# A GpSimd gather loop that waits, before every second group of eight, for the group just issued

## The chip, the cores and the metric

The kernel runs on one core of one Trainium2 chip. The metric is the device time of one execution in microseconds (us), lower is better. Three timed runs of the kernel before gave 5600.55, 5603.81 and 5605.70 us; their median, 5603.81 us, is the number to compare with.

## The reference, cut to what matters

The reference is a stack of four graph layers over 3125 nodes of 64 features and 100000 edges sorted by destination. The changed stage is the third layer, an edge-weighted mean:

```python
h = jnp.maximum(_layernorm(x, axis=-1), 0.0)
# h is (3125, 64), e (edge_attr_64) is (100000, 64), src and dst are (100000,)
msg = h[src] * e
summed = jax.ops.segment_sum(msg, dst, num_segments=n_nodes)
cnt = jax.ops.segment_sum(jnp.ones((msg.shape[0],), msg.dtype), dst, num_segments=n_nodes)
h_N = summed / jnp.maximum(cnt, 1.0)[:, None]
x = x + jnp.concatenate([h, h_N], axis=1) @ W.T + b
```

The layers before it (an attention layer and two mean layers) give x and h; the layer behind it is an attention layer over the same edges. Every layer needs the full result of the one ahead.

## The kernel before, in words

The 100000 edges are cut into 782 tiles of 128 edges, one edge to a partition. `tile_sum` (the third layer) treats the tiles in batches of eight: 97 batches of eight and one of six, numbered b = 0 to 97. Buffers for rows and for edge attributes form a ring of 12 batches (RING).

Each engine has its own program, and semaphores set the order between them:

- GpSimd (POOL), L1133 to L1144: for each tile one indirect DMA (L1142) that fetches, for each of 128 partitions, the 64-feature row of the edge's source node out of `hidden_rows` in device memory. Each gather of batch b adds 16 to the semaphore `rows_in[b % 12]` when it has landed. From b = 12 on GpSimd first waits at L1139 until TensorE has finished b - 8 rounds of sums, since the ring slot is used again.
- SyncE (SP), L1116 to L1131: loads the edge attributes of a batch (L1128, 256 KB each), the first 12 at once and then one whenever VectorE has finished the multiplication of the batch 12 earlier. On the way it does some loads and stores for the fourth layer (`windows3.load` at b = 12, `windows3.fill` at b = 48).
- VectorE (DVE), L1146 to L1184: builds the one-hot matrix of each round of eight steps (`one_hot`, L1153, 128x1000), waits for the eight gathers and the attributes of a batch and multiplies them (`messages`, L1159, 128x512), and adds eight partial sums out of PSUM (`accumulate`, L1169, 125x64 each). In rounds 16, 20 and 24 it also does preparatory work for the fourth layer (`windows3`).
- TensorE (PE), L1186 to L1205: eight matmuls of a round (L1203), one-hot times rows, which sum the edges of one node window. There are 101 rounds of eight steps for the 98 batches.

The wait of VectorE for the rows of batch b is written out as base + 16 x 8 x (b // 12) + 16 x (tiles of b), so it passes when all gathers of that batch have landed. When the last sums are added, all engines meet at the end of the stage and the next block, `finish_mean` (L1303 onward), begins.

The fourth layer, `attend3`, gathers 782 tiles too (L1738, rows of 73 numbers out of `table3`), into a ring of 320 tiles. It is not touched by the change, but it has a wait of the same kind: ahead of each eight gathers GpSimd waits at L1737 until the eight before them have landed. From tile 320 on there is ahead of that wait a second one, for sums of TensorE:

```python
if t >= RING3 and t % 8 == 0:
    pool.wait_ge(sums_ready, (t + 7 - RING3 + NW - 1) // STEPS + 1)
if t and t % U == 0:
    pool.wait_ge(*landed(t // U - 1))
```

Of the kernel before, what the change touches and what calls it, by code (L numbers as in the profile page):

```python
# [32 lines left out]
U = 8  # L33
# [20 lines left out]
LAST = E - (TILES - 1) * TILE  # L54
TB = (TILES + TILE - 1) // TILE
RING = 12
PACK = 16
BLK = 128
J = 16
NW = W * BLK // J  # L60
STEPS3 = TILES + NW - 1
KJ = -(-STEPS3 // PACK) * PACK
STEPS = 4
# [18 lines left out]
STEPS2 = TILES + W - 1  # L82
KT = -(-STEPS2 // PACK) * PACK

# [1004 lines left out]
def tile_sum(nc, m, tag, edge_attr):  # L1089
# [3 lines left out]
    with ExitStack() as stack:  # L1093
        s = Scope(nc, stack, tag, m.shared)
        rows = s.sb("rows", [TILE, RING, U, F])
        attr = s.sb("attr", [TILE, RING, U, F])
        hot = [s.sb(f"hot{i}", [TILE, U, P]) for i in range(4)]
        sum_ps = [s.ps(f"sum_ps{i}") for i in range(4)]
        hot_ready, msg_ready, sums_ready, acc_ready, zeroed = (
            s.sem(n) for n in ("hot_ready", "msg_ready", "sums_ready", "acc_ready", "zeroed"))  # L1100
        attr_in = s.sems("attr_in", RING)
        rows_in = m.rows_in
# [3 lines left out]
        def tiles_of(b):  # L1106
            return min(U, TILES - U * b)
# [4 lines left out]
        def finished(b):  # L1112

            return b - RING + 4

        @block.sync  # L1116
        def _(sp):
            for b in range(batches):
                if b == RING:
                    windows3.load(sp)  # L1120
                if b == 4 * RING:
                    windows3.fill(sp)
                if b >= RING:
                    sp.wait_ge(msg_ready, b - RING + 1)
                n = tiles_of(b)
                whole = n if b + 1 < batches else n - 1
                first = b * U * TILE
                sp.dma_start(attr[:, b % RING, 0:whole, :], edge_attr[first:first + whole * TILE, :].rearrange(  # L1128
                    "(t e) f -> e t f", e=TILE)).then_inc(attr_in[b % RING], 16)
                if whole < n:  # L1130
                    sp.dma_start(attr[0:LAST, b % RING, whole, :], edge_attr[E - LAST:E, :]).then_inc(attr_in[b % RING], 16)  # L1131

        @block.gpsimd  # L1133
        def _(pool):
            nc.gpsimd.memset(m.acc[:, :, 0:F], 0.0).then_inc(zeroed, 1)
            windows3.gpsimd(pool)
            for b in range(batches):
                if b >= RING:
                    pool.wait_ge(sums_ready, finished(b))  # L1139
                for t in range(tiles_of(b)):  # L1140
                    k = U * b + t
                    pool.indirect_dma_start(rows[:, b % RING, t, :], None, m.hidden_rows[:, :],  # L1142
                                            bass.IndirectOffsetOnAxis(ap=m.tile_src[:, k:k + 1], axis=0)
                                            ).then_inc(rows_in[b % RING], 16)  # L1144
# [212 lines left out]
class Windows3:  # L1357
# [4 lines left out]
    def __init__(self, nc, s, m):  # L1362
# [9 lines left out]
        self.tile_f, self.window_f = s.sb("w3_tile_f", [TILE, KJ]), s.sb("w3_window_f", [TILE, KJ])  # L1372
        self.weights = s.sb("w3_weights", [1, PACK])
        self.starts = s.sb("w3_starts", [TILE, 2, TB, 2])
# [965 lines left out]
```

## Time and profile before

| | |
|---|---|
| median of three runs | 5603.81 us |
| profiled execution, its own time | 5594.23 us |
| span of the profiled execution | 5592.5 us |
| mean granted TensorE clock, share of full speed | 0.738 |
| VectorE busy | 3538.5 us (63%) |
| TensorE busy | 3327.7 us (60%) |
| GpSimd busy | 2264.4 us (40%) |
| third layer, from its first gather to its last | 2792.7 to 3843.6 us |

The times of the rows are from one profiled execution and count from the start of its span. "Busy" is the time in which an engine executes; the idle time ahead of an instruction is put down to what released it. The shares of the whole span are averages over stages with different limits, so a stage has to be read by itself.

### The profile page before, as it was taken

How to read it: one execution, taken by the hardware profiler on the slowest of the kernel's cores; microseconds unless marked ns; L12 is line 12 of the kernel's file. 1: busy time of each engine (PE TensorE's matmuls, PEld its weight loads, DVE VectorE, ACT ScalarE, POOL GpSimd, SP SyncE). 2: the span in 40 equal slices, each digit the busy share in tenths (PEclk: the TensorE clock that was granted, in tenths of full speed). 3: DMA queues.
4: the chain of work that ended last, by engine and by line, in shares of the span. 5: the costliest groups of instructions: out<-in, count | busy, mean ns of one | idle time of the engine just before them, and what ended most of it. 6: DMA issues, size and time to landing. Idle time of an engine off the chain costs nothing. (4 is left out here: it accounts for less than half of the span.)

```text
span 5592.5 us, 59061 instructions
## 1 busy us (share of the span) xinstructions
PE 3327.7 (60%) x14332; PEld 2159.5 (39%) x14332; DVE 3538.5 (63%) x6569; ACT 2179.9 (39%) x3989; POOL 2264.4 (40%) x2086
## 2 busy tenths in 40 slices
PE   5666669998999999888734333334023242342664
PEld 3555534444444444345433333334013232332652
DVE  5999989999999999820135333334135454554876
ACT  4999968887887888700000000000001011111300
POOL 0000013333333333300077777773666666666300
PEclk8999989999999999989856555555555555555556
DMA  2555554444444444398532422210312111111011
GB/s 71 162 162 162 162 144 115 115 114 112 116 120 105 115 114 113 82 212 187 115 66 47 91 53 49 50 41 19 38 28 37 31 36 31 30 36 30 8 42 32
DMA packets 546254, 474.36 MB, mean 85 GB/s; under 512 B 185773, under 2 KB 439736, under 8 KB 545085
## 3 DMA queue, kind: packets, MB, share of 16 engines
q1 hardware_dynamic: 493723, 416.13, 29.6%
q0 software_dynamic: 52288, 55.34, 5.7%
q8 instruction: 109, 1.79, 0.1%
q14 instruction: 134, 1.10, 0.1%
HBM read 351.39 MB, written 119.84 MB: 84 GB/s over the span
## 5 line engine op out<-in xcount | busy, mean ns | idle before, releaser
L814 PE MATMUL l_sum_ps<-arena,sums 125*65 125x500 f32 (+1 forms) x2600 | 1138.1, 576 | 9.9 <-ACT arena L775 4.8
L1738 POOL DMA_INDIRECT l_rows<-table,tile_src x782 | 791.9, 1013 | 412.6 <-issue 209.9
L1142 POOL DMA_INDIRECT l_rows<-hidden_rows,tile_src x782 | 813.7, 1041 | 238.3 <-issue 238.3
L693 POOL COPY arena<-arena 125x750 f32<-125x750 f32 (+1 forms) x400 | 542.6, 1360 | 890.9 <-PE l_count_ps L803 856.5
L759 ACT ACTIVATE arena<-arena,far_left 125x750 f32<-125x750 f32 (+1 forms) x800 | 713.3, 939 | 281.0 <-DVE arena L712 281.0
L712 DVE SCALAR_TENSOR_TENSOR arena<-arena,far_past 125x750 f32<-125x750 f32 (+1 forms) x800 | 803.0, 1044 | 16.1 <-DMA arena<-score_rows 16.1
L723 DVE SCALAR_TENSOR_TENSOR arena<-arena,l_count_ps 125x750 f32<-125x750 f32 (+1 forms) x800 | 734.9, 959 | 95.7 <-ACT arena L764 48.8
L1203 PE MATMUL l_sum_ps<-l_rows,l_hot 128*125 x1612 | 359.8, 414 | 679.2 <-issue 612.5
L1203 PEld LDWEIGHTS l_sum_ps<-l_rows,l_hot 128*125 128x125 f32 x1612 | 341.3, 322 | 698.1 <-issue 697.3
L764 ACT ACTIVATE arena<-arena 125x1500 f32<-125x1500 f32 (+1 forms) x400 | 596.1, 1491 | 0.0
L506 PE MATMUL l0tab_count_ps<-l0tab_pair_hot,l0tab_src_hot 125*125 125x325 bf16 x2592 | 427.6, 307 | 224.9 <-issue 199.4
L814 PEld LDWEIGHTS l_sum_ps<-arena,sums 125*65 125x65 f32 x2600 | 351.2, 140 | 537.0 <-issue 536.7
L1932 PE MATMUL l_sum_ps<-l_rows,l_hot 128*128 x1962 | 478.0, 424 | 78.4 <-DVE l_hot L1843 43.1
L1932 PEld LDWEIGHTS l_sum_ps<-l_rows,l_hot 128*128 128x128 f32 x1962 | 436.1, 328 | 119.2 <-issue 116.3
L803 PEld LDWEIGHTS l_count_ps<-ident,arena 125*125 125x125 f32 x2500 | 312.9, 191 | 395.5 <-issue 337.7
L506 PEld LDWEIGHTS l0tab_count_ps<-l0tab_pair_hot,l0tab_src_hot 125*125 125x125 bf16 x2592 | 330.4, 137 | 322.3 <-issue 302.2
L803 PE MATMUL l_count_ps<-ident,arena 125*125 125x125 f32 x2500 | 370.1, 286 | 132.9 <-POOL arena L693 57.6
L1242 ACT ACTIVATE l_end_dense_sb<-l_end_ps_t 128x500 f32<-128x500 f32 (+1 forms) x7 | 3.6, 542 | 1100.4 <-PE l_end_ps_t L1228 1100.4
L470 DVE TENSOR_SCALAR l0tab_pair_hot<-code_iota,fine_pair_code 125x650 bf16<-125x650 f16 x1296 | 420.4, 398 | 1.0 <-PE l0tab_count_ps L506 1.0
L1159 DVE TENSOR_TENSOR l_rows<-l_rows,l_attr 128x512 f32<-128x512 f32 x98 | 69.7, 711 | 540.6 <-DMA l_rows<-hidden_rows,tile_src 540.6
L485 ACT ACTIVATE arena<-node_iota,fine_src_code 125x125 f32<-125x125 f32 x1296 | 405.8, 384 | 0.0
L1896 PE MATMUL l_far_ps<-ident,l_rows 128*64 128x128 f32 (+1 forms) x104 | 24.7, 417 | 616.1 <-DMA l_rows<-table,tile_src 616.1
(440 smaller groups left out, 3383.4 us busy)
## 6 DMA issues: line engine op xcount, KB each, us to landing
arena<-counts SPq DMA_DIRECT2D x300, 328.1 KB
counts<-arena SPq DMA_DIRECT2D x324, 284.4 KB
arena<-counts SPq DMA_DIRECT2D x17, 2843.8 KB
arena<-counts SPq DMA_DIRECT2D x100, 382.8 KB
l_attr<-edge_attr_in SPq DMA_DIRECT2D x97, 256.0 KB, 3.0
arena<-score_rows SPq DMA_DIRECT2D x24, 732.4 KB
l_rows<-hidden_rows,tile_src POOLq DMA_INDIRECT x782, 2.5
l_rows<-table,tile_src POOLq DMA_INDIRECT x782, 2.5
```

The source lines that it names most:

```text
L506: last = nc.tensor.matmul(self.ps[b][0:P, c, 0:CW // 2], self.src_hot[b][:, t, :], self.pair_hot[b][:, t, c * (CW // 2):(c + 1) * (CW // 2 ...
L693: g.tensor_copy(laid[k % 2][:, 0:n * P].rearrange("p (b v d) -> p b v d", b=n, d=D), raw[k % RAWS][:, 0:n * P].rearrange("p (v b d) -> p b ...
L712: last = v.scalar_tensor_tensor(scores(k)[:, i, :], rows[:, 1, i, :], m.far_past[:, w, h:h + 1], rows[:, 0, i, :], ALU.add, ALU.max)
L723: last = v.scalar_tensor_tensor(here, here, LOWEST, over(count_ps[0:P, c, 0:hi - lo].unsqueeze(1), (P, PAIR, hi - lo)), ALU.max, ALU.mult)
L759: last = nc.scalar.activation(here, here, ACT.Relu, scale=-1.0, bias=m.far_left[:, w, h:h + 1])
L764: nc.scalar.activation(scores(k), scores(k), ACT.Exp, scale=-1.0).then_inc(raised, 1)
L803: last = nc.tensor.transpose(count_ps[0:P, i // per, o:o + P], laid[k % 2][:, i * P:(i + 1) * P], m.ident[0:P, 0:P])
L814: last = nc.tensor.matmul(sum_ps[0:F + 1, c, 0:hi - lo], h_one[:, w, :], z[k % ZS][:, lo:hi], start=(w == 0), stop=(w == W - 1))
L1142: pool.indirect_dma_start(rows[:, b % RING, t, :], None, m.hidden_rows[:, :], bass.IndirectOffsetOnAxis(ap=m.tile_src[:, k:k + 1], axis=0) ...
L1203: last = nc.tensor.matmul(sum_ps[r % 4][0:P, j * F:(j + 1) * F], hot[r % 4][:, j, :], flat[:, bass.ds(place, 1), :].rearrange("p a f -> p ...
L1738: pool.indirect_dma_start(rows[:, t % RING3, :], None, m.table3[:, :], bass.IndirectOffsetOnAxis(ap=m.tile_src[:, t:t + 1], axis=0)).then_ ...
L1932: last = nc.tensor.matmul(sum_ps[g % 4][:, i * (F + 1):(i + 1) * (F + 1)], hot[g % 3][:, i, :, :].rearrange("p h j -> p (h j)"), rows[:, b ...
```

## The change

GpSimd gets one more wait, at b = 2, 4, ..., 96: ahead of the first gather of such a batch it waits until the eight gathers of batch b - 1, which it has just issued, have landed. That is 48 waits; from b = 12 on, 43 of them stand behind the wait for the sums. No other engine's program is changed.

```diff
 RING = 12
+REST = 2
 PACK = 16
...
             for b in range(batches):
                 if b >= RING:
                     pool.wait_ge(sums_ready, finished(b))
+                if b and b % REST == 0:
+                    pool.wait_ge(rows_in[(b - 1) % RING], m.rows_base[(b - 1) % RING] + 16 * U * ((b - 1) // RING + 1))
                 for t in range(tiles_of(b)):
                     k = U * b + t
                     pool.indirect_dma_start(rows[:, b % RING, t, :], None, m.hidden_rows[:, :],
```

## Rows read from the trace of the kernel before

**Rows 1.** The page's costliest groups: lines of the stage (busy, mean ns | idle before, releaser).

```profile
L1142 POOL DMA_INDIRECT l_rows<-hidden_rows,tile_src x782 | 813.7, 1041 | 238.3 <-issue 238.3
L1203 PE MATMUL l_sum_ps<-l_rows,l_hot 128*125 x1612 | 359.8, 414 | 679.2 <-issue 612.5
L1159 DVE TENSOR_TENSOR l_rows<-l_rows,l_attr 128x512 f32<-128x512 f32 x98 | 69.7, 711 | 540.6 <-DMA l_rows<-hidden_rows,tile_src 540.6
```

**Rows 2.** Stage: window, length, busy PE, PEld, DVE, ACT, POOL, clock, DMA share, GB/s.

```profile
2789.00:3867.00 1078.00, 389.28 (x1674) 353.48 (x1674) 387.24 (x1082) 0.00 (x0) 817.08 (x788) 0.52 0.26 54
```

**Rows 3.** Waits (us in total, times, longest), stage; below the dots SyncE's queue.

```profile
DVE l_rows L1159 <- DMA l_rows<-hidden_rows,tile_src: 540.6, 87, 16.4
...
SPq L1128 <- DVE l_rows L1159: 845.7, 84, 25.7
```

**Rows 4.** The gathers of L1142 by themselves: durations, starts, time to landing.

```profile
L1142 POOL DMA_INDIRECT l_rows<-hidden_rows,tile_src x782: 947/952/1961, 2792.7 to 3843.6; - x196
...
DMA to landing us min/median/max: 2.3/2.5/3.8
```

**Rows 5.** Timeline around one batch in the stage's middle: start, us, engine, operation [idle].

```profile
3309.62 0.95 POOL L1142 DMA_INDIRECT l_rows<-hidden_rows,tile_src  x1 [0.30 <-issue]
3310.88 0.95 POOL L1142 DMA_INDIRECT l_rows<-hidden_rows,tile_src  x1 [0.30 <-issue]
3312.02 0.69 DVE L1159 TENSOR_TENSOR l_rows<-l_rows,l_attr 128x512 f32<-128x512 f32 x1 [6.03 <-DMA l_rows<-hidden_rows,tile_src]
3312.14 1.40 POOL L1142 DMA_INDIRECT l_rows<-hidden_rows,tile_src  x1 [0.30 <-issue]
3312.63 1.30 DVE L1169 TENSOR_TENSOR sums<-sums,l_sum_ps 125x64 f32 x4
...
3313.84 0.95 POOL L1142 DMA_INDIRECT l_rows<-hidden_rows,tile_src  x1 [0.30 <-issue]
...
3326.69 1.19 DVE L1153 TENSOR_TENSOR l_hot<-tile_rel,node_row 128x1000 f32<-128x1000 f32 x1
3326.92 1.79 POOL L1142 DMA_INDIRECT l_rows<-hidden_rows,tile_src  x1 [0.30 <-issue]
...
3333.95 0.69 DVE L1159 TENSOR_TENSOR l_rows<-l_rows,l_attr 128x512 f32<-128x512 f32 x1 [6.07 <-DMA l_rows<-hidden_rows,tile_src]
...
3337.40 1.19 DVE L1153 TENSOR_TENSOR l_hot<-tile_rel,node_row 128x1000 f32<-128x1000 f32 x1
```

**Rows 6.** GpSimd's waits in the fourth layer, 3962 to 4456 us, tiles below 320.

```profile
POOL l_rows L1738 <- DMA l_rows<-table,tile_src: 70.4, 38, 2.8
```

**Rows 7.** GpSimd's waits in the fourth layer, 4456 to 5186 us, tiles from 320 on.

```profile
POOL l_rows L1738 <- DMA l_rows<-table,tile_src: 113.5, 50, 2.6
POOL l_rows L1738 <- PE l_sum_ps L1932: 18.8, 8, 3.0
```

**Rows 8.** Timeline, GpSimd: the fourth layer's waits at tiles 312 and 320.

```profile
4443.60 0.95 POOL L1738 DMA_INDIRECT l_rows<-table,tile_src  x1 [0.31 <-issue]
4446.39 0.95 POOL L1738 DMA_INDIRECT l_rows<-table,tile_src  x1 [1.83 <-DMA l_rows<-table,tile_src]
...
4455.17 0.95 POOL L1738 DMA_INDIRECT l_rows<-table,tile_src  x1 [0.30 <-issue]
4458.38 0.95 POOL L1738 DMA_INDIRECT l_rows<-table,tile_src  x1 [2.25 <-DMA l_rows<-table,tile_src]
```

**Rows 9.** Timeline: the stage's last gather, what follows it, and the next block.

```profile
3843.56 0.95 POOL L1142 DMA_INDIRECT l_rows<-hidden_rows,tile_src  x1 [0.30 <-issue]
3846.72 0.69 DVE L1159 TENSOR_TENSOR l_rows<-l_rows,l_attr 128x512 f32<-128x512 f32 x1 [4.29 <-DMA l_rows<-hidden_rows,tile_src]
...
3867.48 0.18 DVE L1303 TENSOR_SCALAR l_end_inv<-degree 125x25 f32<-125x25 f32 x1 [0.86 <-PEq L139]
```

**Rows 10.** Attribute loads of L1128: time to landing.

```profile
L1128 SPq DMA_DIRECT2D l_attr<-edge_attr_in x98: 367/368/1386, 2789.1 to 3720.2; - x98
...
DMA to landing us min/median/max: 2.8/3.0/5.4
```

## The prediction, made before the changed kernel was run

> **What bounds the kernel now.** The chain of waits that the page follows back from the end covers only the last few per cent of the span and never reaches the third layer, so the stage is read by itself. First the costliest groups: VectorE waits 540.6 us ahead of its multiplication, and what ends that wait is a landed gather; TensorE is idle 679.2 us; GpSimd's 782 gathers are preceded by idle time of one kind only, 238.3 / 782 = 0.305 us each, released by nothing but the issue itself [rows 1]. Then the busy times in the stage: of 1078 us VectorE works 387 and TensorE 389, GpSimd's instructions 817; the DMA engines are busy a quarter of the time [rows 2]. GpSimd is therefore the pacemaker: it issues gather behind gather, without a wait. 782 gathers of 1.041 us with 0.305 us between them are 1052 us, and from the first start to the last the trace has 1051 [rows 1, 4]. VectorE waits for rows 87 times out of 98; in the other 11 it is late itself, from the work that it does for the fourth layer [rows 3]. SyncE's attribute loads wait for VectorE (845.7 us), and are 12 batches ahead [rows 3]. What lengthens GpSimd's loop lengthens the stage, as long as no other engine becomes the bound, and each batch has about 10.8 us in which VectorE and TensorE work 4 us.
>
> The timeline shows one more thing. A gather takes 0.952 us at the median but 1.041 in the mean [rows 1, 4]: 0.089 us more, 0.71 us per batch of eight. That excess has a place. The gather that starts at 3312.14 while VectorE's L1159 runs takes 1.40; L1159 ends at 3312.71, and the gather's extra 0.45 reaches to 3312.59. The one at 3326.92, inside L1153 (3326.69 to 3327.88), takes 1.79, and its extra 0.84 reaches to 3327.76 [rows 5]. So a gather that begins inside one of these two instructions is held until 0.12 us before that instruction's end. The 0.95 us gathers of the same rows began outside them, also the one (3313.84) that follows on L1169, whose second operand comes out of PSUM. Which gathers are hit depends only on where they fall against VectorE, and the change moves just that.
>
> **The wait itself.** At b = 2, 4, ..., 96 GpSimd stops until the eighth gather of b - 1 has landed. Without the wait the next gather begins 0.952 + 0.305 = 1.26 us after the eighth; its rows land 2.5 us after its start [rows 4], and VectorE, which waits for the same count, begins 2.40 us after (3309.62 to 3312.02) [rows 5]. So the wait is never met on arrival. The stage shows no such pause, but the fourth layer does: there GpSimd waits for the eight gathers just issued, ahead of each eight. Its price comes in two sizes. Below tile 320, where the landing wait is the only one, the idle time is 70.4 / 38 = 1.85 us [rows 6]; from tile 320 on, where a wait for TensorE's sums stands ahead of it, 113.5 / 50 = 2.27 us [rows 7]. The step falls exactly at tile 320 (1.83 at tile 312, 2.25 at tile 320) [rows 8], so I put it down to the second wait. The changed loop has the same two forms in the same order: 5 rests (b = 2 to 10) have the landing wait alone, 43 (b = 12 to 96) have the wait for the sums ahead of it. Against the usual 0.305 us a rest adds 1.85 - 0.305 = 1.545 us, or 2.27 - 0.305 = 1.965 us. By themselves the waits come to 5 x 1.545 + 43 x 1.965 = 7.7 + 84.5 = 92.2 us.
>
> By the Trainium skill (DMA: Bandwidth & Descriptors, Anatomy of one DMA — SWDGE (gpsimd) path) a DMA issued from GpSimd takes about 2.0 us plus its bytes over 436 GB/s, most of it the receipt of the write, which an issuer that doesn't wait never pays; for 32 KB that is, as an estimate, 2.08 us. Rows 4 have 2.5 us, and the row decides; with the page's figure each rest would be 0.4 us shorter and the sum below about 19 us smaller.
>
> **What the rest gives back.** Count from the start of the eighth gather (0). VectorE's L1159 begins at 2.40 and holds gathers that begin before 2.40 + 0.69 - 0.12 = 2.97. L1153 begins 3.45 us after L1159 (3333.95 to 3337.40) [rows 5], at 5.85, and holds those that begin up to 6.92. With both waits GpSimd resumes at 0.95 + 2.27 = 3.22, and its gathers begin at 3.22, 4.48, 5.73 and 6.99: all four miss. The last does so by only 0.07 us, so I keep 0.05 us of the usual 0.71. Such a rest costs 1.965 - 0.71 + 0.05 = 1.305 us. With the single wait it resumes at 2.80, loses 0.17 to L1159, and its gather at 6.73 loses 0.19 to L1153: 1.545 - 0.71 + 0.36 = 1.195 us. The batch behind each rested one keeps its 0.71: its phase is set again by the next eighth gather. Where VectorE is late (11 batches, so some 6 rests) there is no such phase and nothing comes back: 1.965 us.
>
> Sum: 37 x 1.305 = 48.3, 6 x 1.965 = 11.8, 5 x 1.195 = 6.0, together 66.1 us.
>
> **What hides nothing of it, and what else moves.** Behind the waiting instruction stand only the gathers of the batch itself and all after it. VectorE waits for them, TensorE for VectorE. Rows landed early are no cover, since VectorE already takes each batch on landing. SyncE's attribute loads follow VectorE's multiplication and shift with it; they land in 3.0 us [rows 10] and stay 12 batches ahead. The wait for the sums was met before and is met the more so. After the last gather the stage needs 24 us of sums as before, and the next block starts behind the meeting of all engines (3867.48) [rows 9], so the delay passes whole to the end. The stage's clock is low already (0.52) [rows 2], and TensorE isn't the bound.
>
> The profiled execution took 5594.2 us (span 5592.5): 5660.3 after. The median of the runs lies 9.6 us above that execution, so for the median I take 5603.8 + 66.1 = 5669.9, that is 5670 us.
>
> **Rivals.**
> - *No relief.* The pauses cost what they cost in the fourth layer, and the loss to VectorE stays at 0.71 per batch, because a small shift puts the gathers back under L1153 (0.07 us is the margin). 92.2 us, 5696. For it: the thin margin. Against it: restart and L1159 hang on the same landing, so their distance should repeat.
> - *Slow landing.* A gather with nothing behind it lands later: the stage's last one begins at 3843.56 and VectorE at 3846.72, 3.16 us instead of 2.40 [rows 9]. 48 x 0.76 = 36 more, 5706. Against it: the fourth layer's waits have nothing behind them either and restart after 2.79 and 3.23 us [rows 8].
> - *Cheap pause.* The second wait's 0.42 us belongs to something else in the fourth layer, and the relief is full: 48 x (1.83 - 0.305 - 0.71) = 39, 5643.
> - *Nothing happens.* The count asked for is met on arrival (a count too low by one batch would do it), or another engine hides the pause: 5604. Against it: the count is the one for which VectorE waits 540.6 us [rows 3].
> - *Faster.* The pause locks GpSimd and VectorE into a phase in which the gathers of both batches of a pair miss L1159 and L1153. The relief is then 2 x 0.71 = 1.42 us a pair, and if GpSimd restarts as promptly as VectorE, at 2.40 instead of 1.26, the pause costs 1.14: 48 x -0.28 = -13, 5590. It decides once the pause adds less than 1.42 us; rows 6 and 7 have 1.545 and 1.965, and the second batch of a pair has no reason to change phase.
>
> **How the numbers follow.** Forecast 0.62, no relief 0.17, slow landing 0.08, cheap pause 0.08, nothing 0.03, faster 0.02. Runs of this kernel scatter by some 5 us, so 0.2% (11 us) is about what can be told from no change: slower 0.95, same 0.03, faster 0.02. The range takes in the case without relief with the scatter, and nearly reaches the cheap pause: 5645 to 5703.
>
> **What would show it.** In the changed kernel's trace GpSimd has 48 idle times released by `l_rows` landing, near 1.85 us (5) and 2.27 us (43), about 107 us in all; the mean of a gather falls from 1.041 to about 1.01 us, and the batches behind a rest open with gathers of 0.95 us through their fourth; the stage lasts about 1117 us from its first gather to its last; the fourth layer is unchanged. The prediction is wrong if the 43 pauses differ from 2.27 by over 0.5 us, if the mean of a gather doesn't fall or falls by twice as much, or if the stage grows by less than 40 or more than 100 us.

## The result, and the profile after

Seven runs of the changed kernel gave a median of 5688.26 us (5673.61 to 5693.84), eight of the kernel before 5605.37 us (5592.92 to 5609.45). The ratio is 1.0144, with a 95% interval of 1.0131 to 1.0157: the change costs about 83 us. The forecast was 5670 us, 66 us slower, with a range up to 5703. All times compared are those of executions in the fast state; one execution of the kernel before, among those beside e5 to e8, was in the slow one at 16240 us and is left out.

The profiled execution took 5680.52 us (span 5678.8), 86.3 us more than that of before. The costliest groups of the page, the lines that answer to [rows 1] (L1142 is now L1145, L1159 is L1162):

```profile
L1145 POOL DMA_INDIRECT l_rows<-hidden_rows,tile_src x782 | 790.3, 1011 | 339.8 <-issue 227.1
L1206 PE MATMUL l_sum_ps<-l_rows,l_hot 128*125 x1612 | 359.7, 414 | 757.9 <-issue 688.8
L1162 DVE TENSOR_TENSOR l_rows<-l_rows,l_attr 128x512 f32<-128x512 f32 x98 | 68.5, 699 | 620.6 <-DMA l_rows<-hidden_rows,tile_src 620.6
```

The gathers by themselves, the answer to [rows 4] (the last line doesn't hold every gather: the late ones further down are seen in the waits only):

```profile
L1145 POOL DMA_INDIRECT l_rows<-hidden_rows,tile_src x782: 946/952/1941, 2800.3 to 3929.3; - x196
  issue: 227.1, 735
  DMA l_rows<-hidden_rows,tile_src: 112.6, 47
DMA to landing us min/median/max: 2.3/2.5/3.9
```

From its first gather to its last the stage now takes 3929.3 - 2800.3 = 1129.0 us, against 1050.9. These 78.1 us are two terms, both to be read off the first line of the page above and its partner in [rows 1]. GpSimd's idle time grew from 238.3 to 339.8 us: +101.5. Its busy time fell from 813.7 to 790.3 us: -23.4. The waiting took 101 us, and 23 of them came back because gathers were held less. Behind the last gather the two traces agree (5678.8 - 3929.3 = 1749.5 us against 1748.9). The other 7.6 us of the profiled difference lie ahead of the stage, where the first gather starts at 2800.3 instead of 2792.7.

Two batches of the changed kernel's timeline (start, us, engine, operation, idle time before it):

```profile
3314.37 0.95 POOL L1145 DMA_INDIRECT l_rows<-hidden_rows,tile_src  x1 [0.30 <-issue]
3316.78 0.69 DVE L1162 TENSOR_TENSOR l_rows<-l_rows,l_attr 128x512 f32<-128x512 f32 x1 [6.05 <-DMA l_rows<-hidden_rows,tile_src]
...
3317.50 0.95 POOL L1145 DMA_INDIRECT l_rows<-hidden_rows,tile_src  x1 [2.17 <-DMA l_rows<-hidden_rows,tile_src]
...
3320.24 1.19 DVE L1156 TENSOR_TENSOR l_hot<-tile_rel,node_row 128x1000 f32<-128x1000 f32 x1
3321.26 1.00 POOL L1145 DMA_INDIRECT l_rows<-hidden_rows,tile_src  x1 [0.30 <-issue]
...
3332.33 1.19 DVE L1156 TENSOR_TENSOR l_hot<-tile_rel,node_row 128x1000 f32<-128x1000 f32 x1
...
3332.61 1.74 POOL L1145 DMA_INDIRECT l_rows<-hidden_rows,tile_src  x1 [0.31 <-issue]
```

The eighth gather starts at 3314.37, VectorE at 3316.78, 2.41 us later; GpSimd restarts at 3317.50, 3.13 us later and behind VectorE's L1162. Its fourth gather (3321.26) falls into the end of L1156 and is held 0.05 us: this is the rested batch as forecast. In the batch behind it, without a rest, the gather at 3332.61 falls into the beginning of L1156 and is held 0.79 us, as before the change.

One pause was not forecast. The longest waits of GpSimd in the changed kernel, and the stretch around the longest (first SyncE's queue, then the two engines):

```profile
POOL l_rows L1145 <- issue: 227.1, 735, 2.5
POOL l_rows L1145 <- DMA l_rows<-hidden_rows,tile_src: 112.6, 47, 13.0
```

(The 48th rest, at b = 66, stands in the first of the two lines, with its 2.5 us.)

```profile
3216.48 0.60 SPq L1420 DMA_DIRECT2D firsts<-l_w_blank  x1
...
3225.86 1.10 SPq L1426 DMA_DIRECT2D found_rows<-l_w_last_i  x1
...
3235.05 0.95 POOL L1145 DMA_INDIRECT l_rows<-hidden_rows,tile_src  x1 [0.30 <-issue]
...
3247.77 0.29 SPq L1429 DMA_DIRECT2D found_index<-found_rows  x1
3248.27 0.69 DVE L1162 TENSOR_TENSOR l_rows<-l_rows,l_attr 128x512 f32<-128x512 f32 x1 [10.52 <-DMA l_rows<-hidden_rows,tile_src]
...
3248.98 0.95 POOL L1145 DMA_INDIRECT l_rows<-hidden_rows,tile_src  x1 [12.98 <-DMA l_rows<-hidden_rows,tile_src]
```

At 3216.48 SyncE issues a store of 6.3 MB for the fourth layer (`firsts`, L1420), and further small ones follow; the last of them, `found_rows` (L1426), writes 3200 numbers of 4 bytes, each to a place of its own. Two stretches (window, length, busy PE, PEld, DVE, ACT, POOL, clock, DMA share, GB/s; the share adds up packet times and can pass 1):

```profile
3218.00:3235.00 17.00, 3.37 (x16) 3.21 (x16) 3.35 (x9) 0.00 (x0) 12.79 (x14) 0.50 1.04 402
3236.00:3247.00 11.00, 1.94 (x8) 1.76 (x8) 1.55 (x3) 0.00 (x0) 0.00 (x1) 0.50 0.77 14
```

The gather issued at 3235.05 lands 13 us later, and the rest at b = 38 waits for it: 12.98 us instead of 2.2. The packets in the trace tell the two stores apart. Those of the large one (2944 bytes) are through at 3236.1. Until then a packet of the gathers took 0.085 us as usual, though with the engines full the rows came late: VectorE began 6.8 us after the eighth gather of b = 36 instead of 2.4. From 3234 on the store of 4-byte pieces runs, and in the 10 us behind 3236.1 a packet of the gathers took 0.97 us in the mean. So 12 of the 13 us lie behind the last packet of the 6.3 MB, beside and behind the 4-byte store. `found_rows` has landed just before 3247.77, where SyncE goes on, and VectorE begins at 3248.27. No run leaves out either store, so how much each adds is not shown.

The kernel before has the same late landing (its large store is through at 3203.6), and there only VectorE waits for it while GpSimd issues on:

```profile
3217.09 0.69 DVE L1159 TENSOR_TENSOR l_rows<-l_rows,l_attr 128x512 f32<-128x512 f32 x1 [12.74 <-DMA l_rows<-hidden_rows,tile_src]
...
3221.66 0.68 DVE L1159 TENSOR_TENSOR l_rows<-l_rows,l_attr 128x512 f32<-128x512 f32 x1
...
3226.84 0.68 DVE L1159 TENSOR_TENSOR l_rows<-l_rows,l_attr 128x512 f32<-128x512 f32 x1
```

The next multiplications follow 4.6 and 5.2 us apart instead of 10.8: the batches issued meanwhile are worked off from the ring, and nothing is lost.

### The profile page after: what moved, and what is told of

The parts are those of the page before. It is cut to its first block and busy times, and to the rows that moved or that the text cites. A ratio compares the mean times of both kernels' runs of the same rounds, so it can differ in the third digit from the quotient of the medians.

```text
span 5678.8 us, 59104 instructions
## 1 busy us (share of the span) xinstructions
PE 3335.2 (59%) x14332; PEld 2164.3 (38%) x14332; DVE 3537.4 (62%) x6569; ACT 2179.8 (38%) x3989; POOL 2237.8 (39%) x2086
## 5 line engine op out<-in xcount | busy, mean ns | idle before, releaser
L1145 POOL DMA_INDIRECT l_rows<-hidden_rows,tile_src x782 | 790.3, 1011 | 339.8 <-issue 227.1
L1935 PE MATMUL l_sum_ps<-l_rows,l_hot 128*128 x1962 | 478.5, 424 | 78.1 <-DVE l_hot L1846 42.0
L1162 DVE TENSOR_TENSOR l_rows<-l_rows,l_attr 128x512 f32<-128x512 f32 x98 | 68.5, 699 | 620.6 <-DMA l_rows<-hidden_rows,tile_src 620.6
```

What stands on the lines that cost most here:

```text
L1935: last = nc.tensor.matmul(sum_ps[g % 4][:, i * (F + 1):(i + 1) * (F + 1)], hot[g % 3][:, i, :, :].rearrange("p h j -> p (h j)"), rows[:, b ...
```

## The experiments

Every experiment is judged by the two terms of the stage. In this table they are worked out from the gather's line of each page against the kernel that it is compared with; "whole" is the difference of the medians.

| kernel, against | idle | busy | stage | whole |
|---|---|---|---|---|
| changed, before | +101.5 | -23.4 | +78.1 | +82.9 |
| e11 (changed again), before | +100.6 | -22.7 | +77.9 | +73.3 |
| e1 no rest at 38 and 40, before | +83.6 | -24.0 | +59.5 | +57.1 |
| e2 rest at every batch, before | +187.6 | -50.1 | +137.4 | +139.9 |
| e3 wait two gathers later, before | +10.3 | -0.3 | +10.0 | +10.3 |
| e4 one wait per rest, before | +78.5 | -8.0 | +70.4 | +71.0 |
| e5 light VectorE, before | 0.0 | -63.7 | -63.7 | -64.8 |
| e6 light VectorE with rests, e5 | +98.8 | -1.4 | +97.3 | +93.7 |
| e7 PSUM operand, before | -0.1 | -29.9 | -30.0 | -25.0 |
| e8 PSUM operand with rests, e7 | +98.1 | -15.2 | +83.0 | +77.9 |
| e9 PSUM operand, multiplication later, before | -0.1 | -62.3 | -62.3 | -56.6 |

Theory: a rest costs GpSimd the time until the eighth gather has landed and it has restarted, gives back what its batch then isn't held by VectorE, and meets the stores for the fourth layer once. (The expectations call all of these stores by the largest, "the 6.3 MB store".) Rivals: pauses without relief; a price of the wait instruction itself; the long pause as chance.

**e1, no rest behind the stores.**

```diff
-                if b and b % REST == 0:
+                if b and b % REST == 0 and b not in (38, 40):
```

> The rest is left out at b = 38 and b = 40 alone, the two behind the 6.3 MB store for the fourth layer; 46 rests stay. Theory (the 12.98 us pause at b = 38 is that store holding back the gathers' landing, and GpSimd had no need to wait for it): the pause goes and no other takes its place, stage from first to last gather 1129 - 12.7 - 1.2 = about 1115 us, whole about 14 us less than the changed kernel, some 69 us over the kernel before. Rival (the store costs its time wherever the next rest stands): a long pause shows up at b = 42 or 36 and the stage stays at 1127 to 1129.

```profile
L1145 POOL DMA_INDIRECT l_rows<-hidden_rows,tile_src x782 | 789.7, 1010 | 321.9 <-issue 225.2
POOL l_rows L1145 <- DMA l_rows<-hidden_rows,tile_src: 96.7, 46, 2.3
```

The first line is the page's, the second from the waits. The longest pause is 2.3 us, and the stage took 1110.4 us, 5 less than forecast. Landings were quicker in this group of runs: the pauses behind two waits have a mean of 2.16 us instead of 2.22, which over 41 of them is 3 us. The ratio is 1.0103 (1.0086 to 1.0120), 57.1 us over the kernel before where 69 were expected; the stage, with 59.5, is the closer measure. The long pause belongs to this place of the program, where the stores run, and appears at no other rest; which of the stores makes it is not told by e1.

**e2, a rest ahead of every batch** (REST = 1).

> A rest ahead of every batch (97 instead of 48; 11 with the landing wait alone, 86 behind the wait for the sums). Theory (a pause of 1.75 or 2.22 us, less 0.71 us of held gathers that a rested batch loses): 97 x 1.24 = 120 us, 9 more where the phase gives nothing back, about 25 for landings held up by the 6.3 MB store, stage 1051 + 154 = about 1205 us (1190 to 1215), the mean of a gather down to about 0.965 us. Rival (pauses without relief, a gather's mean stays near 1.01 to 1.04): 97 x 1.86 + 25 = 205, stage about 1256.

```profile
L1145 POOL DMA_INDIRECT l_rows<-hidden_rows,tile_src x782 | 763.6, 976 | 425.9 <-DMA l_rows<-hidden_rows,tile_src 213.8
POOL l_rows L1145 <- DMA l_rows<-hidden_rows,tile_src: 213.8, 96, 7.2
```

The stage took 1188.3 us, the mean of a gather fell to 0.976: relief is there, at twice the rests about twice as large (50.1 against 23.4 us), and "pauses without relief" is out by 68 us. The theory's own 1205 was 17 too high. Its 25 us for the store were the worst term: the two pauses there are 6.4 us (b = 37, while the 6.3 MB are written) and 7.2 us (b = 38, beside the 4-byte store), together about what the changed kernel pays in one. One more long pause, 4.3 us, stands at b = 1: the first batch lands about 5 us after its eighth gather in every kernel. The ratio is 1.0252 (1.0234 to 1.0269).

**e3, the same waits two gathers later.**

```diff
-                if b and b % REST == 0:
-                    pool.wait_ge(...)
                 for t in range(tiles_of(b)):
                     k = U * b + t
+                    if t == 2 and b and b % REST == 0:
+                        pool.wait_ge(...)
```

> The same 48 waits, but each stands ahead of the third gather of its batch instead of the first. Theory (the cost is the idle time until the landing, 2.4 us after the eighth gather began; the third gather begins at 3.77, so the wait is met on arrival): the pauses vanish except the one at the 6.3 MB store (about 10 us left), stage about 1062 us, whole about 10 us over the kernel before. Rival (a wait instruction for a landing has a price of its own, some 0.42 us each as the second wait has): 20 us more, stage about 1082.

```profile
L1145 POOL DMA_INDIRECT l_rows<-hidden_rows,tile_src x782 | 813.4, 1040 | 248.6 <-issue 238.0
POOL l_rows L1145 <- DMA l_rows<-hidden_rows,tile_src: 10.7, 1, 10.7
```

Of 48 waits one is left that anybody waits at, the one at the stores (10.7 us). The stage took 1060.9 us, forecast 1062; the whole 1.0019 (1.0009 to 1.0029). A wait that is met on arrival costs nothing here, even 47 times: the price of a rest is GpSimd's idle time up to the landing and its restart.

**e4, one wait at each rest.**

```diff
-                if b >= RING:
-                    pool.wait_ge(sums_ready, finished(b))
...
                 for t in range(tiles_of(b)):
                     k = U * b + t
+                    if t == 4 and b + 1 >= RING and b + 1 < batches:
+                        pool.wait_ge(sums_ready, finished(b + 1))
```

> The 48 rests stay where they are; the wait for TensorE's sums of each batch from b = 12 on is moved four gathers ahead, into the batch before, so that no rest has a second wait beside it. Theory (the second wait costs 0.47 us of restart, but a restart at 1.75 falls back under VectorE's two instructions): all pauses 1.75 us, held time of a rested batch 0.5 instead of 0.03 us, stage unchanged within 4 us of 1129. Rival A (the longer pause has another cause): pauses stay at 2.22. Rival B (held time doesn't depend on the restart): pauses 1.75, held time as before, stage 1129 - 43 x 0.47 = 1109.

```profile
3304.99 0.95 POOL L1145 DMA_INDIRECT l_rows<-hidden_rows,tile_src  x1 [0.30 <-issue]
3307.45 0.69 DVE L1162 TENSOR_TENSOR l_rows<-l_rows,l_attr 128x512 f32<-128x512 f32 x1 [6.09 <-DMA l_rows<-hidden_rows,tile_src]
3307.68 1.28 POOL L1145 DMA_INDIRECT l_rows<-hidden_rows,tile_src  x1 [1.74 <-DMA l_rows<-hidden_rows,tile_src]
...
3310.90 1.19 DVE L1156 TENSOR_TENSOR l_hot<-tile_rel,node_row 128x1000 f32<-128x1000 f32 x1
3311.77 1.15 POOL L1145 DMA_INDIRECT l_rows<-hidden_rows,tile_src  x1 [0.30 <-issue]
```

The pauses from b = 12 on fell from 2.22 to a mean of 1.71 us: the second wait was the reason for the longer pause. And the quicker restart runs into VectorE: at 3307.68 inside L1162 (held 0.33), at 3311.77 inside L1156 (held 0.20). Idle time falls by 23.0 us against the changed kernel, busy time rises by 15.4. The stage is 1121.3 us, 4 us below the forecast band; with the quicker landings of this group of runs, as in e1, it is at its edge. Two thirds of what the shorter pause saves is lost again. The ratio is 1.0132 (1.0116 to 1.0149).

**e5 and e6, VectorE light**, without and with the rests. The one-hot (from the fifth round on) and the multiplication handle 2 columns instead of 125 and 64, so these two leave out most of the third layer's sums.

```diff
-                v.tensor_tensor(hot[r % 4][:, :, :], ...
+                n = P if r < 4 else 2
+                v.tensor_tensor(hot[r % 4][:, :, 0:n], ...
...
-                v.tensor_tensor(rows[:, b % RING, :, :], ...
+                v.tensor_tensor(rows[:, b % RING, :, 0:2], ...
```

> Kernel before (no rests), but VectorE's one-hot (from the fifth round on) and multiplication touch only 2 of their 125 or 64 columns, so part of the third layer isn't computed; waits and gathers are the same. Theory (gathers are held only by those two instructions): a gather's mean falls from 1.041 to about 0.96 us, stage 1051 - 63 = about 988 us. Rival (the excess has another cause, such as the DMA queue): the mean stays at 1.04 and the stage at 1051.

> The changed kernel with the same two instructions cut to 2 columns (part of the third layer isn't computed). Against e5_light_none the 48 rests then have nothing to give back. Theory: 5 x 1.44 + 43 x 1.91 + 10.7 at the store = 100 us more than e5_light_none, stage about 1088. Rival (relief was no part of the sum): the difference stays at 78 us as between the kernels before and after, stage about 1066.

The page's line of e5, then that of e6:

```profile
L1142 POOL DMA_INDIRECT l_rows<-hidden_rows,tile_src x782 | 750.0, 959 | 238.3 <-issue 238.3
```

```profile
L1145 POOL DMA_INDIRECT l_rows<-hidden_rows,tile_src x782 | 748.6, 957 | 337.1 <-issue 227.0
```

With the two instructions this short the excess of the gathers is gone: the stage of e5 took 987.2 us (forecast 988). With nothing to give back the rests cost 97.3 us of stage (forecast 100), not 78. The 19 us between them are the relief of the changed kernel, measured by its absence; its own page has 23.4, and the pauses of e6 behind two waits were shorter than those of the changed kernel (a mean of 2.16 us against 2.22, 3 us over 42 rests), which closes most of the gap.

**e7 and e8, the one-hot reads its node numbers from PSUM**, without and with the rests.

```diff
+            v.tensor_copy(node_ps[:, 0:P], m.node_row[:, :]).then_inc(node_copied, 1)
+            dve.wait_ge(node_copied, 1)
...
-                                over(m.node_row[:, :].unsqueeze(1), (TILE, U, P)), ALU.is_equal)
+                                over(node_ps[:, 0:P].unsqueeze(1), (TILE, U, P)), ALU.is_equal)
```

> Kernel before (no rests), with the node numbers that the one-hot compares against read from PSUM, where they are copied once, instead of from SBUF; all is computed. Theory (only an instruction with both operands in SBUF holds a gather): L1153 no longer holds any, only the multiplication does, about 0.25 us per batch instead of 0.71; stage 1051 - 42 = about 1009 us, whole about 42 us faster than the kernel before. Rival (any long VectorE instruction holds gathers): stage 1051, no gain.

> The changed kernel with the one-hot's node numbers read from PSUM; all is computed. Theory: against e7_psum_none the rests cost 43 x (1.91 - 0.25) + 5 x 1.36 + 10.7 = 89 us, more than the 78 between before and after, as there is less to give back; stage about 1098. Rival (cost of a rest doesn't depend on held gathers): 78, stage about 1087 if e7_psum_none is at 1009.

```profile
3505.76 0.69 DVE L1160 TENSOR_TENSOR l_rows<-l_rows,l_attr 128x512 f32<-128x512 f32 x1 [5.68 <-DMA l_rows<-hidden_rows,tile_src]
3505.91 1.36 POOL L1143 DMA_INDIRECT l_rows<-hidden_rows,tile_src  x1 [0.30 <-issue]
...
3509.20 1.19 DVE L1154 TENSOR_TENSOR l_hot<-tile_rel,l_node_ps 128x1000 f32<-128x1000 f32 x1
3510.08 0.95 POOL L1143 DMA_INDIRECT l_rows<-hidden_rows,tile_src  x1 [0.30 <-issue]
```

In e7 the gather at 3510.08 begins 0.88 us into the one-hot and takes 0.95 us, where a gather at that place was held 0.20 us with the operand in SBUF (3311.77 in e4). The one-hot is as long as before (1.19 us); only where it reads has changed. Over the whole stage: in the kernel before, 93 gathers begin inside the one-hot and 90 of them are held, 43.7 us in all; in e7, 96 begin inside it and none is held. The stage took 1020.9 us, 12 more than forecast: the multiplication still holds a gather (0.41 us at 3505.91), and it now does so in 84 batches, 35.8 us in all, where in the kernel before it did in 45, 21.4 us. The whole is faster than before, 0.9952 (0.9935 to 0.9970), 25 us where 42 were expected. The rests cost e8 83.0 us against e7, midway between the forecast 89 and the rival's 78, so the sum alone doesn't decide; its term does: less comes back (15.2 us against 23.4). The forecast was too high by the error of e7, since a rest avoids 0.4 and not 0.25 us of holding.

By the Trainium skill (GPSIMD Engine Reference, Key points) GpSimd shares its SBUF interfaces with VectorE and contends with VectorE instructions in a 2-port mode or with two SBUF inputs; e7 agrees, 29.9 us of busy time by moving one of the two inputs to PSUM.

**e9, the multiplication a little later.**

```diff
                 dve.wait_ge(attr_in[b % RING], ...)
+                v.tensor_copy(later[:, :], node_ps[:, 0:64]).then_inc(later_done, 1)
+                dve.wait_ge(later_done, b + 1)
```

> As e7_psum_none (no rests, node numbers in PSUM; all is computed), and VectorE does a small copy out of PSUM between the landing of a batch's rows and its multiplication L1159, so that this starts some 0.3 us later, behind the start of the gather that it used to hold. Theory (a gather is held only if it begins inside the instruction): the mean of a gather falls to about 0.96 us as in e5_light_none, the stage to about 990 us, the whole about 60 us faster than the kernel before and 30 us faster than e7_psum_none. Rival (the multiplication holds whichever gather is running or next): mean stays at 1.00 as in e7_psum_none, stage about 1021.

```profile
3508.85 0.23 DVE L1161 COPY l_later<-l_node_ps 128x64 f32<-128x64 f32 x1 [4.96 <-DMA l_rows<-hidden_rows,tile_src]
3508.96 0.95 POOL L1144 DMA_INDIRECT l_rows<-hidden_rows,tile_src  x1 [0.30 <-issue]
3509.11 0.69 DVE L1163 TENSOR_TENSOR l_rows<-l_rows,l_attr 128x512 f32<-128x512 f32 x1
```

The gather at 3508.96 begins 0.15 us ahead of the multiplication and takes 0.95 us; in e7 the order was the other way round and it took 1.36. The stage took 988.6 us (forecast 990), the mean of a gather is 0.961. All is computed, and the whole is 5550.30 us against 5606.91, ratio 0.9899 (0.9883 to 0.9915): faster than both kernels, by the PSUM operand of e7 and one added instruction.

**e11, the changed kernel once more.**

> The changed kernel once more, on this chip. Its first profile had the stage 78.1 us longer, but also began the stage 7.6 us later than the kernel before. Theory (what stands ahead of the stage is scatter): the stage starts within 2790 to 2805 us, not tied to the change, it lasts 1124 to 1129 us, and the whole is 76 to 84 us over the kernel before. Rival (the change costs some 5 to 8 us outside its stage): start again near 2800 and the whole 84 us or more over.

The stage starts at 2796.5 and takes 1128.8 us, 77.9 more than before; over all profiled kernels it started between 2791.9 and 2804.1 us without any pattern in what was changed. The whole is 5680.25 us, 73.3 over the kernel before, ratio 1.0136 (1.0119 to 1.0153), 3 us short of the forecast band. The two comparisons of the whole, 82.9 and 73.3, lie on both sides of the 77.9 and 78.1 of the stage, and nothing of the change was found outside its stage.

## Why the prediction was right, and where it missed

- *What bounds the stage*: right. GpSimd issues without a wait, and its delay passes whole to the end (1749.5 against 1748.9 us behind the last gather).
- *The price of the wait*: right in kind, a little high in size. The five single-wait pauses were 1.73 to 1.77 us (1.85 forecast), those behind two waits had a mean of 2.22 (2.27). The means of [rows 6, 7] contained a few longer pauses of the fourth layer. That is 0.5 + 2 us too much. e3 shows that it is the idle time up to the landing that costs, e4 that the longer form is due to the second wait.
- *What the rest gives back*: right in kind. A rested batch behind two waits was held 0.10 us in the mean (0.05 forecast), a single-wait one 0.54 (0.36), one without a rest 0.78 (0.71). The rule itself was a little too wide: of the 77 gathers that begin inside the multiplication in the kernel before, the 32 that begin less than 0.045 us behind its start are not held. In all 23.4 us came back; 37 x 0.66 + 5 x 0.35 = 26 were forecast.
- *The 11 batches in which VectorE does not wait for rows*: this step failed. I put all of them down to VectorE's work for the fourth layer, said that half are rested and give nothing back, and priced them at 1.965 us. Counted out of the timeline, the rested batches there (b = 18 to 26, 38 and 40) are held by -0.02 to 0.30 us all but one (b = 18, 1.61 us), 2.1 us together against 6.0 in the kernel before, so they do give back; the batches between them (19 to 25) lose 1.8 us more than before. And at b = 37, the batch for which the rest at b = 38 waits, it wasn't VectorE that was late but the rows, by the stores for the fourth layer. A wait for landing there costs what the landing takes: 12.98 - 0.305 = 12.7 us instead of 1.97. This is the missing 10.7 us; e1 removes it. The prediction said that landing takes 2.5 us from the median of [rows 4] and of SyncE's work only that attribute loads shift; it never asked which of SyncE's other transfers the gathers would meet.
- *The sum*: 66.1 forecast, 78.1 in the stage. 66.1 + 10.7 for the stores + 2.7 less given back - 2.5 for shorter pauses = 77.0; the last 1.1 us are spread over the ordinary gaps between gathers. That the median of 5688 lies within the stated range is no merit of the sum: the upper end was put there for the case without relief, which did not happen, and it made room for a pause that nobody had priced.
- *Rivals*: "no relief" (5696) is nearer to the median of 5688 than the forecast is and is wrong all the same: its 92.2 us of stage miss the 78.1, and e6 shows that the relief exists by taking it away. "Slow landing" is out by the pauses, "cheap pause" too, since the 0.47 us are the second wait's (e4); though e4 also shows that there is little profit in removing it. "Nothing" and "faster" are out. The unrested batches kept their phase, as was said against the last.

## What to carry to other kernels

On an engine that sets the pace by issuing DMAs back to back, a wait for the transfer just issued costs more than the landing time less one issue: here that is 2.5 - 1.26 = 1.24 us, and the rests added 1.44 us with one wait and 1.92 with two, the rest being the restart. The same wait two issues later costs nothing, unless other transfers hold up the landing there, and not only large ones. When such a wait is weighed, list every transfer of the other queues that the waiting engine will now meet: without the wait its issue runs past them. And read the difference between the mean and the median of a group: here it was 69 us, 65 of them gathers held by two VectorE instructions, and moving one operand to PSUM and one start by 0.3 us brought 62 us back in the stage and 57 in the whole.

## What the runs showed that was not expected

- A second wait ahead of the same DMA, already met, lengthens the restart after the first by about 0.45 us (1.71 against 2.16 us in e4 and e1).
- What decides whether a gather is held is when it begins: started 0.15 us before the multiplication it takes 0.95 us (e9), 0.15 us after its beginning 1.36 (e7). The border lies just behind the start: in the kernel before, gathers that begin up to 0.04 us after it take 0.95 us, and the multiplication takes up to 0.77 us instead of 0.69. An instruction added to VectorE took the ratio to the kernel before from 0.9952 to 0.9899.
- The longest delay of a gather's packets did not come beside the 6.3 MB store, where one took 0.085 us, but in the 10 us behind it, beside and after the store of 4-byte pieces, where one took 0.97 us in the mean. In each of the twelve kernels the second figure is 0.8 us or more.
- The restart of GpSimd after a landing comes 0.23 us (one wait) or 0.72 us (two waits) behind VectorE's, though both wait for the same count (3307.45 and 3307.68 in e4, 3316.78 and 3317.50 in the changed kernel).
